# Casts of the mask by GpSimd and a reordered front in a four-layer graph kernel

### What does this kernel compute?

```python
x = layernorm(x + attention0(x, adj))            # neighbour scores: leaky_relu(h @ fc_w + fc_b) @ attn_w + attn_b
x = layernorm(x + (adj == 1) @ x + x)            # layer 1: plain sums over the mask
x = layernorm(x + attention8(x, adj, Q, K, V, a, P))   # layer 2: eight heads
x = layernorm(x + elu_attention(x, adj, W, a3))  # layer 3
```

### What was edited?

- GpSimd casts mask tiles 2 to 8 and 10; ScalarE keeps 0, 1 and 9. ScalarE copies all blocks of tiles 4 to 7, 9 and 10; VectorE has tiles 0 to 3 and 8.
- The last tile's rows, and the features' last rows, are loaded as a multiple of 16 rows and a remainder. The mask's remainder goes into a buffer of its own and has a GpSimd cast of its own. The loads of the weights wait for tile 9.
- The features' first transposes come out in two copies. The hidden layer is computed with nodes on partitions; the neighbour's term is added to the bias; the score is a product and a row sum on VectorE, with `attn_w` spread by a matmul.
- The first group's three-way split moves from VectorE to ScalarE and GpSimd, behind the mask's copies. The `sums1` order changes, the first `x_transposed` moves ahead of the weights' folding, and idle matmuls are moved, taken out and added.

```diff
-PIECES = ([(0, P)], [(0, D), (D, LAST)])
-BOTH_ON_ACT = (8, 9, 10)
+WHOLE = LAST // 16 * 16
+BOTH_ON_ACT = (4, 5, 6, 7, 9, 10)
+CAST_ON_POOL = (2, 3, 4, 5, 6, 7, 8, 10)
+XPARTS = ((0, 4), (4, T))
...
 # SyncE
             for t in range(T):
                 if t >= STAGES:
-                    sp.wait_ge(an_ready, t - STAGES + 1)
-                for lo, hi in PIECES[t == T - 1]:
-                    sp.dma_start(STAGE[lo:hi, t % STAGES, :], adj[t * P + lo:t * P + hi, :]).then_inc(adj_in[t], 16)
+                    wait_cast(sp, t - STAGES)
+                if t == T - 2:
+                    sp.dma_start(LAST_ROWS[LAST - 16:LAST, :], adj[N - 16:N, :]).then_inc(tail_in, 16)
+                rows = WHOLE if t == T - 1 else P
+                sp.dma_start(STAGE[0:rows, t % STAGES, :], adj[t * P:t * P + rows, :]).then_inc(adj_in[t], 16)
+            sp.wait_ge(adj_in[T - 2], 16)
...
 # GpSimd
+            def group_rest(n):
+                lo, hi = GROUPS[n]
+                pool.wait_ge(mid_hi, n + 1)
+                nc.gpsimd.tensor_tensor(RES[:, lo:hi, :], X[1][:, lo:hi, :], XS[1][:, lo:hi, 0:D], ALU.subtract).then_inc(mid_rest, 1)
+                pool.wait_ge(mid_mid, n + 1)
+                alone(nc.gpsimd.tensor_tensor(XS[1][:, lo:hi, 2 * D:3 * D], RES[:, lo:hi, :], XS[1][:, lo:hi, D:2 * D], ALU.subtract), mid_split)
+            for t in range(2, 9):
+                cast(t)
+            pool.wait_ge(tail_in, 16)
+            alone(nc.gpsimd.tensor_copy(AN[WHOLE:LAST, T - 1, 0:N], LAST_ROWS[WHOLE:LAST, :]), an_tail)
+            cast(10)
             rstd(0, *GROUPS[0])
+            group_rest(0)
             rstd(1, *GROUPS[1])
...
+            group_rest(1)
             rstd(2, *GROUPS[2])
...
 # ScalarE
-            for t in range(2, T):
-                cast(t)
-                block_copied(t - 1, t - 1 in BOTH_ON_ACT)
...
+            for t in range(4, 8):
+                block_copied(t, True)
+            cast(9)
+            block_copied(8, False)
...
+            block_copied(9, True)
+            block_copied(10, True)
+            group_hi(0)
+            group_mid(0)
+            pattern(2)
+            pattern(3)
+            group_hi(1)
+            group_mid(1)
...
 # VectorE
+            def weighted():
+                dve.wait_ge(hid_read, 1)
+                link(nc.vector.tensor_tensor(CEN[:, :, :], HID[:, :, :], ATWB[:, 0:D].unsqueeze(1).to_broadcast([P, T, D]), ALU.mult))
+                link(nc.vector.tensor_reduce(SC[:, 1, :], CEN[:, :, :], X_AXIS, ALU.add))
...
             attention_sums(0)
-            block_copied(5)
             residual_sums(0)
-            block_copied(6)
             cen0 = variances(0)
-            block_copied(7)
-            input1(0, cen0)
+            block_copied(8)
             attention_sums(1)
+            dve.wait_ge(chain, cen0)
+            scaled(X[1], *GROUPS[0]).then_inc(x_ready, 1)
             residual_sums(1)
...
 # TensorE
-                mm(NEAR1, FC2[:, :], XT[0:D, 1:2], start=True, stop=True).then_inc(near_mm, 1)
-                for c, w in PADDED:
-                    ins = mm(OWN[:, c:c + w], FC1[:, :], XT[:, c:c + w], start=True, stop=True)
+                mm(NEAR1, XT[0:D, 1:2], FC2[:, :], start=True, stop=True).then_inc(near_mm, 1)
+                pe.wait_ge(atw_in, 32)
+                mm(ATWB, ONES[0:1, :], ATROW[:, :], start=True, stop=True)
+                pe.wait_ge(x0t_sb, len(XPARTS))
+                idle_work(7, 2)
+                pe.wait_ge(near_sb, 1)
+                for t in range(T):
+                    ins = mm(OWN[:, t, :], XT[:, t * P:(t + 1) * P], FC1[:, :], start=True, stop=True)
...
-                if it < 5:
-                    scores(*SCORED[it - 2])
...
-            pe.wait_ge(x_ready, 1)
+            pe.wait_ge(mid_split, 1)
             pe.wait_ge(sum0_read, 2)
             sums1(range(0, T), 0, 4)
...
-            pe.wait_ge(x_ready, 2)
-            pe.wait_ge(mid_split, 1)
-            sums1(range(0, T), 4, 8)
+            pe.wait_ge(mid_split, 2)
+            sums1(range(0, 6), 4, 8)
             pe.wait_ge(x_ready, len(GROUPS))
             pe.wait_ge(twice_set, 1)
-            sums1(range(0, T), 8, T)
+            sums1(range(0, 4), 8, T)
+            sums1(range(6, 8), 4, 8)
+            sums1(range(4, 8), 8, T)
+            sums1(range(8, T), 4, 8)
+            sums1(range(8, T), 8, T)
...
             pe.wait_ge(wts_sb, 1)
+            x_transposed(0, X[2], 0)
...
-            idle_work(1, 1)
...
             ab(2)
+            idle_work(7, 2)
...
             x_transposed(1, X[3], 2)
+            idle_work(1, 2)
```

More of the change, by code:

```diff
@@ L60 @@
 B1_FIRST = 512
-MID_GROUP = 1
-SCORED = ((0, 4), (4, 8), (8, T))
 ROW_BANK = (6, 7, 1)
@@ L121, in graph_kernel @@
         NEGC = sb("NEGC", [P, H])
+        LAST_ROWS = LHS1[:, H - 2:H, :].rearrange("p h n -> p (h n)").bitcast(I32)[:, 0:N]
         AB = Z[0:4 * H, T - 1, 0:N]
@@ L145, in graph_kernel @@
         FC2 = sb("FC2", [D, D])
[L146 to L149, removed]
+        ATROW = sb("ATROW", [1, W2])
+        HID = sb("HID", [P, T, D])
         PBB = sb("PBB", [P, D])
@@ L175, in graph_kernel @@
         PSN1 = PSflat[:, 1024:1024 + T * 256].rearrange("p (t n) -> p t n", n=256)
-        OWN = PSflat[0:D, 512:512 + NP]
-        SCORE = PS[:, 3, 400:400 + T]
-        NEAR1 = PS[0:D, 0, 0:1]
+        OWN = PSflat[:, 1024:1024 + T * D].rearrange("p (t d) -> p t d", d=D)
+        NEAR1 = PS[D:W2, 0, 0:D]
+        ATWB = PS[:, 3, 400:400 + W2]
         PSTR = [PSflat[:, 2048 + 1024 * k:3072 + 1024 * k].bitcast(BF16) for k in range(2)]
@@ L209, in graph_kernel @@
         fold_mm, fold_sb, hid_mm, hid_read = sem("fold_mm"), sem("fold_sb"), sem("hid_mm"), sem("hid_read")
-        near_mm, score_mm, v_mm, v_sb = sem("near_mm"), sem("score_mm"), sem("v_mm"), sem("v_sb")
+        near_mm, v_mm, v_sb = sem("near_mm"), sem("v_mm"), sem("v_sb")
         score_dif, score_exp = sem("score_dif"), sem("score_exp")
@@ L216, in graph_kernel @@
         mid_hi, mid_rest, mid_mid, mid_split = sem("mid_hi"), sem("mid_rest"), sem("mid_mid"), sem("mid_split")
-        twice_set = sem("twice_set")
+        twice_set, an_pool, tail_in, an_tail = sem("twice_set"), sem("an_pool"), sem("tail_in"), sem("an_tail")
         ab_mm, r1_first, mid_first, lo_first = sem("ab_mm"), sem("r1_first"), sem("mid_first"), sem("lo_first")
@@ L233, in graph_kernel, with wait_cast @@
         elu_in, elu_exp, out_done = sem("elu_in"), sem("elu_exp"), sem("out_done")
+        def wait_cast(engine, t):
+            on_pool = sum(u <= t for u in CAST_ON_POOL)
+            if t in CAST_ON_POOL:
+                engine.wait_ge(an_pool, on_pool)
+            else:
+                engine.wait_ge(an_ready, t + 1 - on_pool)
         block = ctx.enter_context(nc.Block())
@@ L242, in _ @@
             sp.dma_start(X[0][:, 0:T - 1, :], x[0:(T - 1) * P, :].rearrange("(t p) d -> p t d", p=P)).then_inc(x_in, 16)
-            sp.dma_start(X[0][0:LAST, T - 1, :], x[(T - 1) * P:N, :]).then_inc(x_in, 16)
+            sp.dma_start(X[0][0:WHOLE, T - 1, :], x[(T - 1) * P:(T - 1) * P + WHOLE, :]).then_inc(x_in, 16)
+            sp.dma_start(X[0][WHOLE:LAST, T - 1, :], x[(T - 1) * P + WHOLE:N, :]).then_inc(x_in, 16)
             for t in range(T):
                 if t >= STAGES:
-                    sp.wait_ge(an_ready, t - STAGES + 1)
-                for lo, hi in PIECES[t == T - 1]:
-                    sp.dma_start(STAGE[lo:hi, t % STAGES, :], adj[t * P + lo:t * P + hi, :]).then_inc(adj_in[t], 16)
+                    wait_cast(sp, t - STAGES)
[4 more added lines that the diff above has]
+            sp.wait_ge(adj_in[T - 2], 16)
             for dst, weight, bias in ((QS, Qw, Qb), (KS, Kw, Kb), (VS, Vw, Vb)):
@@ L325, in _, with cast @@
                 nc.gpsimd.tensor_tensor(FOLD3[:, half * D:half * D + D], IDF[0:D, 0:D], IDF[0:D, D - 1:D].to_broadcast([D, D]), ALU.subtract).then_inc(fold3_set, 1)
-            alone(nc.gpsimd.memset(TERMS[96:P, :], 1.0), terms_set)
-            alone(nc.gpsimd.tensor_copy(PICK0[:, :], SEL[:, 0, 0:1].to_broadcast([P, P])), terms_set)
+            def cast(t):
+                pool.wait_ge(adj_in[t], 16)
+                rows = WHOLE if t == T - 1 else P
+                alone(nc.gpsimd.tensor_copy(AN[0:rows, t, 0:N], STAGE[0:rows, t % STAGES, :]), an_pool)
             def rstd(n, lo, hi):
@@ L367, in added @@
                 nc.gpsimd.tensor_tensor(Y[:, :, :], Y[:, :, :], BACK[:, 0:T, 0:D], ALU.add).then_inc(num_added, 1)
+            def group_rest(n):
[9 more added lines that the diff above has]
+            cast(10)
             rstd(0, *GROUPS[0])
+            group_rest(0)
             rstd(1, *GROUPS[1])
[L371 to L375, removed]
+            group_rest(1)
             rstd(2, *GROUPS[2])
-            pool.wait_ge(at_mm, T)
-            pool.wait_ge(an_ready, T)
+            pool.wait_ge(x_ready, len(GROUPS))
+            alone(nc.gpsimd.memset(TERMS[96:P, :], 1.0), terms_set)
```

(113 more changed lines are left out.)

### What does the profiler show before the change?

How to read it: one execution, slowest core, us unless ns; L and a number is a source line. 1 busy time by engine, 2 the same in 40 slices (tenths; PEclk the granted TensorE clock), 3 DMA queues, 4 the chain that set the end, 5 groups by cost and what they waited for, 6 DMA issues and landing times.

```text
span 302.3 us, 5167 instructions
## 1 busy us (share of the span) xinstructions
PE 276.9 (92%) x2105; PEld 171.9 (57%) x2105; DVE 259.0 (86%) x324; ACT 251.4 (83%) x176; POOL 200.4 (66%) x152
## 2 busy tenths in 40 slices
PE   8899899988969999899899999999999999999980
PEld 3598897554635665555565565466466465553360
DVE  3338838699999999999999999999999996656995
ACT  3879888769969999999999999999999999127620
POOL 8601224599996499789969969969969922122804
PEclk9999999999999999999999999999999999996997
DMA  6997000030200200200200110020000000000002
GB/s 179 392 403 137 3 1 2 8 101 0 94 0 0 92 2 0 94 1 2 91 1 2 55 39 0 11 82 0 2 0 2 0 1 2 0 2 1 0 0 46
DMA packets 7530, 13.98 MB, mean 46 GB/s; under 512 B 5007, under 2 KB 5055, under 8 KB 7508
## 3 DMA queue, kind: packets, MB, share of 16 engines
q1 hardware_dynamic: 7122, 13.64, 13.7%
q10 hardware_dynamic: 386, 0.03, 0.1%
HBM read 13.21 MB, written 0.39 MB: 45 GB/s over the span
## 4 chain that ended last, share of the span: by engine, by line
PE 29%; POOL 28%; DVE 26%; issue 10%; ACT 3%; DMA 2%; SPq 1%; DVEq 0%; POOLq 0%
DVE Z L883 18%; POOL Z L359 16%; POOL Y L367 11%; PE PS L1250 6%; PE PS L1099 3%; PE PS L1405 3%; PE PS L1276 3%; DMA Z<-in_adj_dram 2%; PE PS L1092 2%; DVE BACK L903 2%; DVE Z L967 2%; PE PS L1045 2%; PE PS L1074 1%; PE PS L1237 1%; POOL STAT L333 1%
## 5 line engine op out<-in xcount | busy, mean ns | idle before, releaser
L883 DVE COPY_PREDICATED Z<-AT,PS 128x1354 f32<-128x1354 uint16 x88 | 142.9, 1701 | 1.2
L1250 PE MATMUL PS<-Z,XG 128*64 128x384 f32 (+3 forms) x704 | 132.5, 463 | 0.7 <-ACT Z L563 0.6
L359 POOL TENSOR_SCALAR Z<-ROW,B 128x1354 f32<-128x1354 f32 x87 | 124.0, 1439 | 7.6 <-PE PS L1250 7.2
L1237 PE MATMUL PS<-TERMS,LHS 128*64 128x512 bf16 (+1 forms) x528 | 83.7, 357 | 9.0 <-DVE Z L883 8.5
L1250 PEld LDWEIGHTS PS<-Z,XG 128*64 128x64 f32 (+1 forms) x704 | 63.1, 136 | 34.5 <-issue 20.9
L563 ACT ACTIVATE Z<-Z,NEGC 128x2708 f32<-128x2708 f32 (+1 forms) x34 | 81.0, 2412 | 0.3
L548 ACT ACTIVATE Z<-Z 128x2708 f32<-128x2708 f32 (+1 forms) x32 | 77.2, 2414 | 0.3 <-DVE Z L883 0.3
L1237 PEld LDWEIGHTS PS<-TERMS,LHS 128*64 128x64 bf16 x528 | 37.7, 109 | 45.4 <-DVE Z L883 22.3
L367 POOL TENSOR_TENSOR Y<-Y,BACK 128x704 f32<-128x704 f32 x7 | 36.5, 5217 | 19.5 <-DVE BACK L903 19.5
L333 POOL TENSOR_TENSOR STAT<-STAT 128x4 f32<-128x4 f32 (+2 forms) x11 | 12.0, 1087 | 51.2 <-DVE STAT L699 42.4
L892 DVE SCALAR_TENSOR_TENSOR Z<-Z 128x4062 f32<-128x4062 f32 (+1 forms) x10 | 39.9, 4006 | 0.0
(11 more groups left out here) (188 smaller groups left out, 254.2 us busy)
## 6 DMA issues: line engine op xcount, KB each, us to landing
Z<-in_adj_dram SPq DMA_DIRECT2D x10, 677.0 KB, 7.5
ROW<-a_rows_dram SPq DMA_DIRECT2D x7, 677.0 KB, 3.9
Z<-in_adj_dram SPq DMA_DIRECT2D x1, 338.5 KB
X<-in_x_dram SPq DMA_DIRECT2D x1, 320.0 KB
out_dram<-Y SPq DMA_DIRECT2D x1, 256.0 KB
ROW<-in_L_gnn_Qw_dram SPq DMA_DIRECT2D x1, 128.0 KB
ROW<-in_L_gnn_Kw_dram SPq DMA_DIRECT2D x1, 128.0 KB
ROW<-in_L_gnn_Vw_dram SPq DMA_DIRECT2D x1, 128.0 KB
```

The lines of the kernel that those rows point to most:

```text
L359: nc.gpsimd.tensor_scalar(Z[:, t, 0:N], ROW0[h % 2][:, :], 1.0, B0[:, t, h:h + 1], ALU.mult, ALU.add).then_inc(z0_ready, 1)
L883: nc.vector.copy_predicated(Z[:, t, 0:N], AT[:, t, 0:N].bitcast(U16), U[g % 2]).then_inc(z_ready, 1)
L1237: ins = mm(U[g % 2][half * D:half * D + D, c:c + w], LHS1[:, h, t * P + half * D:t * P + half * D + D], TERMS[:, c:c + w], start=True, sto ...
L1250: ins = mm(out_ap, XG[0:k, t, :], lower(t, 6 * n + part, 6 * n + part + 2 * tiles - 1), start=first, stop=last)
```

### What were the times without the change?

| | |
|---|---|
| time, median of 3 runs | 305.93 us (303.12 to 306.2) |
| the profiled execution: own time / span | 304.52 us / 302.3 us |
| granted TensorE clock, mean | 0.983 |
| busy share of the span: PE, DVE, ACT, POOL | 92%, 86%, 83%, 66% |
| busy in 10 to 20 us: PE, DVE, ACT, POOL | 8.97, 2.69, 9.09, 2.47 us |
| busy in 20 to 30 us: PE, DVE, ACT, POOL | 9.38, 8.04, 8.33, 1.08 us |
| transfer rate in 10 to 20 us / 20 to 30 us | 417 / 204 GB/s |

### What did the forecast say?

The mask tiles' chain bounds the front, TensorE and casts nearly balanced: 17.0 us of work plus 0.6 of waits, then a 1 us split wait, start layer 1 sums 3.0 us earlier; 302.9 us, 300.8 to 305.3 in 8 of 10.

### What happened to the run time?

The kernel now needs 0.84% less time.

| | before | after |
|---|---|---|
| time, median of 20 runs each | 305.83 us | 303.70 us |
| ratio after to before | | 0.9916, 95% interval 0.9890 to 0.9942 |
| the profiled execution: own time / span | 304.52 / 302.3 us | 302.97 / 301.2 us |

The change makes the kernel faster by 0.84%, 2.6 us (0.6% to 1.1%). This ratio leaves out the executions in a slower state, four of the 20 after and one of the 20 before, while the medians of the table take in all and are 2.1 us apart. Six of the 20 executions after took 300.84 to 301.68 us, less than any of the 20 before (lowest 303.10); the profiled one, 302.97 us, is not among them. The spans of the profiled pair differ by 1.1 us only, and the trace tells why one pair is not enough here.

The account below looks back on a forecast made before the run.

Parts of the forecast that it names:

- Time won by then reaches the end nearly whole: From the layer 1 sums on: everything behind, including the long head loop, starts off them, so time won or lost by then stays.
- GpSimd's cast at an estimated 1.3 to 1.6 us: Mask casts of 1354 columns moved to GpSimd: about the pace of TensorE's two steps of 1.66 us, nearly balanced.
- the feared 2.3 us: GpSimd's casts this slow beside VectorE's copies: last sums at 37 us, time 308 us; chance of slower 0.09.
- Score products off TensorE: Mask stretch: 22 score products in three groups, 0.98 us a group, leave TensorE for a product and reduction on VectorE.
- About 0.6 us of waits: TensorE, eleven sums and nine sets of transposes: waits added to 17.0 us of work, ending near 30.7 instead of 34.8 us.
- the sums were counted at 1.05 us each: TensorE's attention sums of one mask tile in the steady part: eleven at 1.05 us in the forecast's 17.0 us.
- The first group's split: Behind ScalarE's last copies: two ScalarE copies of 0.35 us, two GpSimd steps of 0.66 and 0.71; TensorE waits about 1 us.
- The power of the second group fits into the sums of the first: Layer 1: the second group's power, like the weights' transposes, was to fit into the first group's sums.
- The third sums reordered: Third sums in a new order: the first normalisation starts earlier, worth 0.3 us.
- The added idle matmuls: Idle matmuls added by the change: they take about the 0.3 us of the reordered third sums back.

### Why was the prediction right in size, and which of its steps missed?

Forecast was 302.9 us from 305.93, a gain of 3.0 us; measured were medians of 303.7 and 305.83 us and a ratio of 0.9916, which is a gain of 2.6 us.

The main cause of the gain, as the traces have it, is the shorter mask stretch, the time from TensorE's first mask transposes to its first layer 1 sums. Three profiles of the front of before took 23.9, 24.5 and 24.4 us for it (mean 24.2), three of the changed front 21.5, 22.0 and 23.1 (mean 22.2); one more of each, altered behind these sums only, 23.6 and 21.5. In the first three of each the sums of layer 1 start 1.9 us earlier in the mean (34.95 and 33.07 us), VectorE's first select of head 0, where the head loop starts, 2.1 us (62.41 and 60.28). That lies within the interval of the measured gain (0.6% to 1.1%, 1.8 to 3.4 us). What shortens the stretch is shown less firmly, by one profile each: with 22 stand-ins for the score products back on TensorE it was 23.4 us, with the casts and copies of before back on ScalarE and VectorE 23.5 us. Their shares in the time were not resolved (ratios of 0.9915 and, with a wait added on GpSimd, 0.9924).

Point by point:

- "Time won by then reaches the end nearly whole": right where VectorE and GpSimd do not lock each other out at the end of head 0. With GpSimd held back there until VectorE's first leaky step was done, the heads took 196.42 us in the kernel before and 196.46 us in the changed one, and the two stayed 2.4 us apart. Without that, it missed in the profiled executions: in six of them the first select lay between 59.55 and 63.01 us but the end of the heads between 258.40 and 259.57, and the two largest leads at the select, 1.7 and 1.4 us over the kernel before, were gone at the end. That the runs gain 2.6 us all the same, with six of the 20 below 301.7 us and none of the 20 before below 303.1, would fit executions without the collision; none of those six was profiled, so that is not shown.
- GpSimd's cast at an estimated 1.3 to 1.6 us: it measured 1.32 us beside VectorE's copies, so the feared 2.3 us did not come.
- Score products off TensorE: the mechanism was right, the term mis-sized. They were counted whole, three groups of together 2.7 us; stand-ins put back moved the layer 1 sums by 1.2 us, and 1.5 us fell into waits that TensorE has anyway.
- "About 0.6 us of waits" on the way to the last attention sums: the step that failed. From its first to its last attention sums TensorE was idle for 2.02 and 3.01 us in two profiles of the changed front, and for 0.56 us in two others, in which the clock had fallen and its work itself took longer. The casts wait for the mask's transfers, 4.0 us on GpSimd in the profile after and 5.0 us in another, and TensorE with them: 1.8 us on ScalarE's cast of tile 9 alone in the worst profile. These sums took 18.0 to 20.2 us where 17.6 were forecast, and those of layer 1 start at 32.5 to 33.7 us instead of 31.7, a lead of 1.9 us in the mean instead of 3.0. It was luck that the miss is no larger: the sums were counted at 1.05 us each and take 0.94 us behind one another, 1.2 us less for eleven.
- The first group's split, forecast to leave TensorE waiting about 1 us: 1.16 us. Its ScalarE copies took 0.42 us each, estimated at 0.35.
- "The power of the second group fits into the sums of the first": nearly. Two pattern copies of ScalarE (2.62 us) stand between the two groups' splits, and TensorE waits 0.35 us for the third group's split at 39.9 us.
- The third sums reordered, worth 0.3 us: from the last layer 1 sum to the first product with the folded weights 3.00 us instead of 3.24. With the wait of 0.35 us nothing is left: from the first layer 1 sum to the first select it takes 26.60 us before and 26.66 after where the clock stays up.
- The added idle matmuls, forecast to take about 0.3 us: not resolved, with ratios of 0.9947 without the two of layer 3 and 0.9873 without the two ahead of the heads, the latter with GpSimd held back.

What was not foreseen is the clock. In two of four profiles of the changed front it stood at half in 11 to 15 and in 49 to 52 us, in the other two not; in the unaltered front of before it did so in 58 to 62 us in two of three. The fall at 11 to 15 us does not show in the start of the layer 1 sums (32.5 and 32.6 us with it, 32.9 and 33.7 without), that at 49 to 52 us cost 1.7 us on the way to the first select (28.3 us instead of 26.7). Idle matmuls put back ahead of these two places gained nothing (0.9944), and the two added in layer 3 gained nothing alone (1.0031). Whether those ahead of the heads would help the old front stays open (with GpSimd held back, 0.9915 with them and 0.9966 without). If they do, part of the gain is theirs.

### What carries over to other kernels?

Work taken off a busy engine is worth only what the next bound leaves: set the arrival of the data against the sum of the engine's steps before counting a removed step whole. Where a profiled pair shows less than the runs do, follow the lead from stage to stage through several profiles, and take out what differs from one execution to the next with the same small edit in both kernels. An order of work that hangs on two engines just passing each other can be fixed with a wait: here one wait on GpSimd made the time of the head loop the same in five profiles of five kernels. It took the kernel before from a median of 305.44 us to 303.38, though the interval of that ratio reaches 1.0006, and the changed one to 300.88 us, with a ratio to the kernel before of 0.9888 instead of 0.9916, intervals overlapping.

### What did the runs show of the hardware?

- VectorE's leaky step, with two SBUF inputs, took 4.38 us where it started ahead of GpSimd's work, and 5.03 to 7.82 us where GpSimd's stream was already running. In the profile after, GpSimd's four tiles behind it took 9.11 us instead of 5.55. The heads varied from 195.4 to 199.8 us in six profiles without the added wait, and from 196.38 to 196.48 us in five with it.
- That step did not always get in when the running GpSimd instruction ended. In the profile after it starts at 79.00 us, during a GpSimd tile that ends at 79.82; two more GpSimd tiles ran from 79.79 to 82.58 us, and it ended 4.2 us behind them, almost its whole length alone. In the profile with 5.03 us it starts at 81.07 us and the next GpSimd tile, from 81.84 us on, took 5.53 us instead of 1.40.
- In later heads the loss is GpSimd's: with VectorE's step from 105.67 us on, its two-input addition of 704 columns, from 105.83 us on in the profile after, took 5.62 us, where another two-input instruction of this size took 1.70 us.
- GpSimd's cast of int32 to bf16 (1354 columns) took 1.32 us, ScalarE's 1.33 us. The Trainium skill's "GPSIMD Engine Reference" (Engine selection) calls GpSimd roughly line-rate for one input; the trace agrees in that the cast took 0.97 ns a column.
- With TensorE busy throughout 8 to 16 us the granted clock fell all the same, to 0.50 in 12 to 14 us, behind 22 matmuls of 64 columns (8.77 to 11.34 us), and not in other executions of the same instructions.
